# An adaLN block with attention and eight experts: joint gating on GpSimd, and its stores ahead of hxl and the scatters

### Which function is being tuned?

```python
mod = (_silu(c) @ wmod).reshape(8, 6, 1, -1)
sa, ca, ga, sb, cb, gb = (mod[:, k] for k in range(6))      # ga, gb: kept at |.| >= 0.25
h = layernorm(x) * (1 + ca) + sa                            # x: (8, 2048, 256) f32
q, k, v = rotary(h @ wq.T), rotary(h @ wk.T), h @ wv.T
x = x + ga * (softmax(q @ k.T / 16) @ v) @ wo.T
h = layernorm(x) * (1 + cb) + sb
top = argmax(softmax(relu(h @ w1 + b1) @ w2 + b2))          # 8 experts, one per token
x = x + gb * (h @ expert_W[top] + expert_b[top])
```

### What was edited?

The two tiles are gated in one operation, after both sums are there, and x is added in one operation. The two stores come next, then hxl, then the two scatters.

```diff
@@ gate_rows
                 for u in range(FULL):
                     pool.wait_ge(rows_in[u], 16 * (g.nD + 1))
-                    pool.wait_ge(d_y, FULL * g.nD + u + 1)
-                    pool.tensor_tensor(y[:, u, :], y[:, u, :], taken_rows[:, u, G], ALU.mult).then_inc(d_gated, 1)
-                for u in range(FULL):
-                    pool.wait_ge(d_gated, FULL * g.nD + u + 1)
-                    pool.tensor_tensor(y[:, u, :], y[:, u, :], taken_rows[:, u, X], ALU.add).then_inc(d_done, 1)
+                pool.wait_ge(d_y, FULL * (g.nD + 1))
+                pool.tensor_tensor(y[:, :, :], y[:, :, :], taken_rows[:, :, G], ALU.mult).then_inc(d_gated, FULL)
+                pool.wait_ge(d_gated, FULL * (g.nD + 1))
+                pool.tensor_tensor(y[:, :, :], y[:, :, :], taken_rows[:, :, X], ALU.add).then_inc(d_done, FULL)
@@ step
                 if g.D:
                     gate_rows(g)
+                    for u in range(FULL):
+                        store_rows(g, u)
+                if g.A:
+                    low_a(g.nA + 1)
                 if g.C:
                     scatter(g.nC, g.bC)
-                if g.A:
-                    low_a(g.nA + 1)
-                if g.D:
-                    for u in range(FULL):
-                        store_rows(g, u)
```

### What does the profiler show before the change?

One profiled execution on the slowest core, in us unless ns is written; L12 is line 12 of the kernel. 1 busy time (PEld: TensorE's weight loads), 2 busy tenths in 40 slices (PEclk: granted clock), 3 DMA queues, 4 the chain that ended last, 5 costly groups with the idle time before them and its releaser, 6 DMA issues.

```text
span 2348.0 us, 54471 instructions
## 1 busy us (share of the span) xinstructions
PE 2267.3 (97%) x16695; PEld 2101.3 (89%) x16695; DVE 1790.6 (76%) x4824; ACT 1018.3 (43%) x2265; POOL 983.2 (42%) x1112
## 2 busy tenths in 40 slices
PE   6799999999999999999999999999999999999975
PEld 5799998999999998999989999899999999899974
DVE  7866678777787778777787777877778777866665
ACT  2344444444544445444454444444354344544430
POOL 4323244434534435434454444443453443433325
PEclk9999999999999999999999999999999999999997
DMA  6211124223233223323323323322323322322225
GB/s 218 77 59 66 65 93 127 87 90 116 94 94 118 97 78 124 100 83 115 112 75 119 114 84 96 120 91 92 116 86 102 118 90 85 113 95 86 89 94 165
DMA packets 138769, 237.35 MB, mean 101 GB/s; under 512 B 16144, under 2 KB 91536, under 8 KB 138624
## 3 DMA queue, kind: packets, MB, share of 16 engines
q1 hardware_dynamic: 114000, 153.34, 22.0%
q0 software_dynamic: 16560, 67.51, 7.3%
q10 hardware_dynamic: 8064, 14.68, 1.6%
HBM read 148.01 MB, written 87.47 MB: 100 GB/s over the span
## 4 chain that ended last, share of the span: by engine, by line
PE 87%; DVE 8%; issue 2%; ACT 2%; DMA 1%; POOL 0%; DVEq 0%; POOLq 0%; ACTq 0%; SPq 0%
PE S L1435 38%; PE O L1526 29%; PE W L1512 9%; PE S L1596 3%; PE M L1443 2%; PE M L1435 2%; DVE kl L989 1%; PE S L1577 1%; DVE bank_max L1000 1%; DVE ptl L1011 1%; DVE turned_x L968 1%; PE M L1550 1%; DVE vl L995 0%; DVE turned_x L1124 0%; PE M L1549 0%
## 5 line engine op out<-in xcount | busy, mean ns | idle before, releaser
L1526 PE MATMUL O<-vh,pth 128*128 128x256 f32 x2048 | 586.4, 286 | 9.2 <-DVE ptl L1011 9.2
L1526 PE MATMUL O<-vh,ptl 128*128 128x256 f32 x2048 | 575.5, 281 | 0.0
L1526 PE MATMUL O<-vl,pth 128*128 128x256 f32 x2048 | 574.4, 280 | 0.0
L744 ACT ACTIVATE pth<-W 128x512 fp32r<-128x512 f32 x512 | 293.0, 602 | 539.8 <-PE W L1512 535.8
L1011 DVE TENSOR_TENSOR ptl<-W,pth 128x512 fp32r<-128x512 f32 x512 | 335.1, 684 | 141.0 <-ACT pth L744 140.7
L1435 PE MATMUL S<-kh,qh 128*128 128x512 f32 x1024 | 427.5, 417 | 7.3 <-DVE kl L989 4.4
L1000 DVE TENSOR_REDUCE bank_max<-S 128x1 f32<-128x512 f32 x512 | 337.7, 684 | 110.7 <-PE S L1435 109.3
L1435 PE MATMUL S<-kh,ql 128*128 128x512 f32 x1024 | 406.1, 397 | 0.0
L1435 PE MATMUL S<-kl,qh 128*128 128x512 f32 x1024 | 405.2, 396 | 0.0
L736 ACT ACTIVATE prob<-S,neg_max 128x512 f32<-128x512 f32 x512 | 344.7, 686 | 137.9 <-DVE neg_max L1006 137.9
L1526 PEld LDWEIGHTS O<-vh,pth 128*128 128x128 f32 x2048 | 386.7, 189 | 18.9 <-DVE ptl L1011 12.9
(11 more groups left out here) (290 smaller groups left out, 4625.5 us busy)
## 6 DMA issues: line engine op xcount, KB each, us to landing
taken_rows<-expert_rows SPq DMA_DIRECT2D x116, 386.0 KB, 3.3
q_in<-q_rotated SPq DMA_DIRECT2D x64, 256.0 KB
x<-in_x SPq DMA_DIRECT2D x64, 256.0 KB, 3.1
xa<-in_x SPq DMA_DIRECT2D x61, 256.0 KB, 3.0
y<-in_expert_b SPq DMA_DIRECT2D x116, 128.0 KB, 3.4
q_rotated<-q_rot ACTq DMA_DIRECT2D x56, 256.0 KB, 2.4
cs<-cos_table SPq DMA_DIRECT2D x61, 128.0 KB, 2.5
cs<-sin_table SPq DMA_DIRECT2D x61, 128.0 KB, 2.8
```

Of the source, the lines that this page charges most:

```text
L744: act.activation(pth[:, k % 2, :], W[k % 2][:, :], ACT.Copy).then_inc(p_high, 1)
L1526: last = pe.matmul(O[:, 0:DIM], l_[:, k % 2, js], r_[:, t, :], start=(k == 0 and j == 0 and l_ is pth and r_ is vh), stop=(k == KB - 1 and ...
```

### How long did it take before?

| | |
|---|---|
| time, median of 3 | 2349.35 us |
| the profiled execution | 2350.89 us, span 2348.0 us |
| TensorE (PE) busy | 2267.3 us, 97% |
| VectorE (DVE) busy | 1790.6 us, 76% |
| ScalarE (ACT) busy | 1018.3 us, 43% |
| GpSimd (POOL) busy | 983.2 us, 42% |
| share of TensorE in the chain that ended last | 87% |
| GpSimd waiting for the first sum of an expert tile (L566) | 273.7 us in 99 waits |

### What was expected?

The prediction took TensorE, busy for 97% of the span, to bound the kernel, so the change could win almost nothing. It summed 2349.35 plus about 0.7 to 2350.0 us, range 2347.0 to 2356.0.

### What happened to the run time?

Change in run time: +1.5%.

The kernel after takes 2384.93 us (median of 4; 2383.34 to 2385.25), beside 2348.78 us for the kernel before on the same chip: ratio 1.0154, 95% interval 1.0140 to 1.0167. It is slower by 36 us, and outside the range that was given (2347 to 2356 us).

A forecast was written before the change was run, and what follows sets the result against it.

The forecast's parts named there:

- That hxl only has to beat TensorE's projections: Step around 1300 us: hxl ends near 1303.7, TensorE's projections first read after 1304.55, leaving some 0.85 us of room.
- That hxl comes 0.4 us later: Step around 1300 us: behind joint product, joint addition and two stores, hxl ends near 1303.7, 0.4 us later than before.
- That the later scatters just fit: Second scatter starts 4.2 us later, lands by 1310.1; VectorE's row rewriting may slip up to 1.0 us, just fitting.
- That the last step's later scatters may cost the tail about 1 us, from which the sum had its 0.7 us: Last step: scatters start about 1 us later, and the tail loading their rows may lose that; about 0.7 us added.
- That joint operations would, at the worst, be stretched so that hxl misses the projections, 2364 us: Strongest way to slower (over 0.2%: 0.18): hxl some 0.3 us late in 47 to 55 steps, about 2364 us.
- That the ends of the batches add nothing: Batch ends: no term in the sum; only two additions there, 2.45 us in place of 1.43, were cited.
- the two stretched additions: One step at a batch's end: two additions took 2.45 us in place of 1.43, cited for possible stretching of joint operations.

### Why was the prediction wrong?

**The main cause.** The joint sum and the stores ahead of hxl together put hxl, the low part that GpSimd makes for the next projections, 0.84 us later against TensorE's work. VectorE's mark, a comparison of 32 numbers in each partition, stands still until hxl is done: 1.67 us in place of 0.83 in a step, 0.19 where hxl is out of its way. VectorE then brings ptl, a low part that TensorE multiplies next, 0.84 us later, TensorE waits for it, and the step grows from 34.56 to 35.25 us. Moving the mark alone, with GpSimd's work left as it was, gave back the step of 34.58 us. So did moving hxl alone ahead of the stores, and the kernel took 2357.13 us in place of 2384.93: 28 of the 36 us came back, and of the other 8, 5.6 are TensorE's waits for kl at the batches' ends. The mark's mean time between 400 and 2200 us beside the step and the time, the two cures last:

| kernel | mark, us | ordinary step, us | time, us |
|---|---|---|---|
| before | 0.83 | 34.56 | 2348.78 |
| new order alone | 0.83 | 34.58 | 2349.58 |
| joint product and sum alone | 0.99 | 34.64 | 2357.78 |
| both, with two separate sums | 1.06 | 34.76 | 2358.56 |
| both, with two separate products | 1.38 | 35.08 | 2375.51 |
| both (the change) | 1.52 | 35.25 | 2384.93 |
| both, hxl ahead of the stores | 0.35 | 34.58 | 2357.13 |
| both, the mark moved ahead | 0.19 | 34.58 | 2377.34 (a new wait at the batches' ends) |

The Trainium skill says under "SBUF — State Buffer", section "Who interferes with whom", that a VectorE instruction with two inputs in the SBUF contends with a GpSimd instruction that reads the SBUF, and that the loser is blocked fully. The traces agree: the mark reads two SBUF tiles and ends 0.04 to 0.07 us behind hxl in every step after 400 us in which it was held, in all the kernels of the table, while the MAX8 just ahead of it, with one input, takes 0.18 us even under hxl. By the same section the order of issue decides who is blocked; the rows do not bear that out, as the kernel after starts the mark up to 0.58 us ahead of hxl and the mark is still the one held.

**That hxl only has to beat TensorE's projections: the step that failed.** The prediction took GpSimd to matter only through what it releases; it gave hxl 0.85 us of room, because its result is read that much later, and called a 0.4 us delay free. The result did stay in time, by 0.42 us. But hxl had a second deadline, the end of its hold on VectorE's mark. The row of the mark, 0.83 us for 32 numbers in each partition, stood in the trace before; the same operation in the last batch, where GpSimd makes no hxl, shows 0.19. The ptl that VectorE makes behind the mark had only about 0.27 us to spare: before, it ended at 1308.58 and TensorE began with it at 1308.91, 0.33 us later; in the changed kernel, where TensorE waits for it, that distance is 0.06. So 0.56 of the 0.84 us reach TensorE, and its first product with the late ptl takes 0.11 us longer (0.39 in place of 0.28).

**That hxl comes 0.4 us later: mis-sized, 0.84.** The first store was priced with a gap of 0.17 us, as the first scatter had. Behind the joint sum it is 0.79, and the store waits for this sum; with two sums it waits only for the first, done 0.7 us earlier, and the gap is 0.16 us with four separate operations and 0.17 with a joint product and two sums. The other 0.2 us is the joint operations themselves, which begin only with the second tile's sum (the prediction gave them 0.48). Neither part is the loss by itself. The order alone costs nothing (2349.58 us), and the joint operations alone cost 9 us. Together they cost 36, because only then does a store stand right behind a joint sum ahead of hxl, and the whole delay exceeds the 0.27 us that ptl had to spare.

**That the later scatters just fit: right.** The prediction's bound gave a landing 5.5 us after TensorE's first projection at the latest, with VectorE's rewriting of the rows slipping by up to 1.0 us; the landing was near 4.1 us (1326.1 and 1322.01). ScalarE's copy began to wait, 149.4 us between 400 and 2200 us, in time that it had free: with the new order alone it waits 109.6 us, and the kernel is no slower; with hxl moved ahead of the stores it waits 203.9 us, and the step is 34.58 us.

**That the last step's later scatters may cost the tail about 1 us, from which the sum had its 0.7 us: fits, but not settled.** From the last mark to the end one execution took 101.8 us before, 102.7 with the new order alone and 103.6 with the change, while times of one kernel differ by 2 to 4 us.

**That joint operations would, at the worst, be stretched so that hxl misses the projections, 2364 us: a wrong way to slower.** They took 1.28 us each, as estimated, and hxl missed nothing. Half the danger was named (a later hxl costs some 0.3 us a step), with the wrong reader at its end; the loss is 0.69 us a step.

**That the ends of the batches add nothing: a term left out.** The prediction took from such an end only the two stretched additions (2.45 us). There VectorE makes a kl, the low part of the keys, from two SBUF tiles while GpSimd gates, and it takes longer beside the longer operations (1.46 us on average before, 1.80 after; 1.50 with two separate sums): TensorE's waits for kl grew from 4.4 to 10.2 us in all. With the joint operations alone they are 10.0 us, and this growth is most of those 9 us. The steps and ends of whole batches hold nearly all of the loss: from GpSimd's kl in one batch to that in the next it is 279.4 us before and 284.7 after, and six such batches make 32 of the 36 us.

**Left open.** Why a store behind a joint sum waits 0.79 us, where the joint sum behind the joint product waits 0.14, is not shown. Nor is why the mark was held from its start, when hxl's own row begins 0.31 us after the mark's. The issue of the store that ran just then does not hold it by itself: in the last batch of the kernel before, the mark takes 0.19 us (from 2066.78) inside such an issue (2066.59 to 2067.55).

### What carries over to other kernels?

When an operation moves, ask not only who reads its result, but which operation of another engine it stands beside: a tiny operation that takes several times its usual time in the trace may be waiting for a neighbour, and its end, set against the neighbour's, tells which one. Fewer and longer operations on GpSimd saved it 17.5 us here and lengthened each hold on VectorE; on an engine that was 42% busy the saving was worth nothing. A wait that a change adds to the list is no proof of cost: look at which row the busiest engine waits for, and undo one part at a time.

### What did the runs show of the hardware?

A GpSimd operation of 1.3 us on SBUF tiles (hxl) held a VectorE operation on two SBUF tiles that by itself takes 0.19 us (the mark) until it ended: the mark ended 0.04 to 0.07 us behind hxl, whether its row started 0.58 us ahead of hxl's or 1.0 us behind it. Operations with one SBUF tile and a number were held too: slot, on two integers per partition, took 0.51 us on average beside the separate products, 1.12 beside the joint one, and 0.17 in the last step, beside no product. The later start of the joint product also helped: VectorE's normalization of xa, which took 617 ns on average beside the first separate product, took 406 ns when the joint product began behind it.
